# Last attention drain of a fused three-layer kernel: third projection chunk ahead of the gate, an earlier heads split, and the last spreading shared by two engines

### What does this kernel compute?

```python
# x (32, 32, 512); ctx_768 (32, 257, 384); 16 heads of 32; all float32
x = x + _L0_xattn_ref(_layernorm(x), ctx_768, mask, Wq, Wk, Wv, Wo)      # cross attention
x = x + _L0_attn_ref(_layernorm(x), Wq, Wk, Wv, Wo, bo)                  # self attention
x = x + _L0_ffn_ref(_layernorm(x), n1_w, qkv_w, o_w, n2_w, gate_w, up_w, down_w)
# inside _L0_ffn_ref:
def attn(x, qkv_w, o_w):                       # causal, 32 positions
    ...
    a = jax.nn.softmax(jnp.where(mask, -1000000000.0, a), axis=-1)
    out = jnp.einsum('bhqk,bhkd->bhqd', a, v).transpose(0, 2, 1, 3).reshape(b, s, d)
    return out @ o_w.T
def moe(x, gate_w, up_w, down_w):              # xf: the rows of x
    gp = jax.nn.softmax(xf @ gate_w.T, axis=-1)
    ew, _ = jax.lax.top_k(gp, K)
    ew = ew / (jnp.sum(ew, axis=-1, keepdims=True) + 1e-09)
    ef = jax.nn.silu(xf @ up_w.T) @ down_w.T
    return (ef * jnp.sum(ew, axis=-1, keepdims=True)).reshape(b, s, d)
x = x + attn(rmsnorm(x, n1_w), qkv_w, o_w)
x = x + moe(rmsnorm(x, n2_w), gate_w, up_w, down_w)
```

### What does the change do?

TensorE does chunk 2 of the projection's first two tiles before the gate logits instead of after the last attend. DVE splits the heads of group 14 before the end of group 15's softmax instead of after two low tiles. Group 15's probabilities are spread by Pool (two copies) and ACT (two copies) instead of by Pool alone (four), and the attend waits for both. On Pool the first half of unit 10's split moves from before group 14's spreading to after it.

```diff
@@ diagonal (Pool)
-                for b in range(4):
+                blocks = 2 if n == GROUPS - 1 else 4
+                for b in range(blocks):
...
-                    if b < 3:
+                    if b < blocks - 1:
@@ order on Pool
             diagonal(13)
-            low_unit(10, (0,))
             diagonal(14)
-            low_unit(10, (1,))
+            low_unit(10)
             diagonal(15)
@@ new on ACT
+            def half_diagonal(n):
+
+                act.wait_ge(pt_ready, n + 1)
+                act.wait_ge(at_full, n - 1)
+                for b in range(2, 4):
+                    rows = slice(32 * b, 32 * b + 32)
+                    last = act.activation(pt_diag[n % 2][rows, :, rows],
+                                          pr_t[n % 2][rows].rearrange("p (n i) -> p n i", i=SEQ), ACT.Copy)
+                last.then_inc(half_ready, 1)
@@ order on ACT
             high_tile(2, 0, 3)
+            half_diagonal(15)
             high_unit(11, (0,))
@@ last_drain (DVE)
                 low_tile(2, 0, 1)
+                low_attend(1, 1, 2)
                 softmax_end(1, 1, 3)
                 low_tile(2, 0, 2)
                 low_tile(2, 0, 3)
-                low_attend(1, 1, 2)
                 low_attend(1, 1, 3)
@@ attend_of (TensorE)
                 pe.wait_ge(diag_ready, n + 1)
+                if n == GROUPS - 1:
+                    pe.wait_ge(half_ready, 1)
@@ order on TensorE
             project(2, 1, 1, (1,))
+            project(2, 1, 0, (2,))
+            project(2, 1, 1, (2,))
             gate_logits(0)
             attend_of(1, 1, 3)
-            project(2, 1, 0, (2,))
-            project(2, 1, 1, (2,))
             project(2, 1, 0, (3,))
```

More of the change, by code:

```diff
@@ L304, in layer_program @@
         bo_added, z_ready = sem("bo_added"), sem("z_ready")
+        half_ready = sem("half_ready")
         top_ready, top_exp, weight_ready = sem("top_ready"), sem("top_exp"), sem("weight_ready")
```

### Where does the old version spend its time?

The page is one execution under the profiler, slowest core; times in us unless marked ns, Lnnn a source line. Parts: engine busy times, 40 slices in busy tenths (PEclk is TensorE's granted clock), DMA queues, the critical chain, the costliest instruction groups (busy, mean ns, idle before and its releaser), DMA issues.

```text
span 818.8 us, 18453 instructions
## 1 busy us (share of the span) xinstructions
PE 802.6 (98%) x7414; PEld 639.7 (78%) x7414; DVE 420.9 (51%) x922; ACT 319.2 (39%) x678; POOL 361.4 (44%) x268
## 2 busy tenths in 40 slices
PE   6999999999999999999999999999999999999998
PEld 5877777777777777777788778878886888888886
DVE  6633344443444433445846487467687684445151
ACT  4133333333333333343336335264263433426140
POOL 2514444444444443435555354534455574335320
PEclk9999999999999999999999999999999999999999
DMA  8103111111111111113311010201102232243301
GB/s 310 62 12 97 40 46 48 48 48 48 48 48 48 48 48 48 48 61 102 103 53 47 15 44 2 91 25 41 52 2 78 78 102 78 78 154 103 104 1 51
DMA packets 22205, 52.42 MB, mean 64 GB/s; under 512 B 3088, under 2 KB 9360, under 8 KB 22032
## 3 DMA queue, kind: packets, MB, share of 16 engines
q1 hardware_dynamic: 22160, 51.79, 19.3%
HBM read 49.61 MB, written 2.16 MB: 63 GB/s over the span
## 4 chain that ended last, share of the span: by engine, by line
PE 93%; POOL 2%; DVE 2%; DMA 1%; SPq 1%; issue 1%; ACT 0%; POOLq 0%; ACTq 0%
PE proj L133 23%; PE proj L135 21%; PE proj L134 21%; PE quad L133 5%; PE quad L135 5%; PE quad L134 5%; PE quad L1506 2%; PE quad L1453 2%; PE quad L1570 2%; PE quad L1580 2%; PE tr L1489 2%; PE quad L1489 2%; PE tr L1534 1%; DMA mask_raw<-in_mask 1%; POOL unit_hi L477 0%
## 5 line engine op out<-in xcount | busy, mean ns | idle before, releaser
L505 POOL TENSOR_TENSOR unit_lo<-raw,unit_hi 128x1024 fp32r<-128x1024 f32 x50 | 124.1, 2492 | 112.8 <-ACT unit_hi L730 112.1
L133 PE MATMUL proj<-unit_hi 128*128 128x512 f32 x378 | 154.7, 409 | 8.3 <-DVE unit_lo L1266 6.3
L135 PE MATMUL proj<-unit_hi,unit_lo 128*128 128x512 f32 x378 | 148.4, 393 | 0.0
L134 PE MATMUL proj<-unit_lo,unit_hi 128*128 128x512 f32 x378 | 148.0, 392 | 0.0
L133 PE MATMUL proj<-xt_s_hi,unit_hi 128*128 128x512 f32 x256 | 101.2, 395 | 0.0
L134 PE MATMUL proj<-xt_s_lo,unit_hi 128*128 128x512 f32 x256 | 99.8, 390 | 0.0
L135 PE MATMUL proj<-xt_s_hi,unit_lo 128*128 128x512 f32 x256 | 99.6, 389 | 0.0
L133 PEld LDWEIGHTS proj<-unit_hi 128*128 128x128 f32 x378 | 71.3, 189 | 34.3 <-issue 20.7
L135 PEld LDWEIGHTS proj<-unit_hi,unit_lo 128*128 128x128 f32 x378 | 71.2, 188 | 15.8
L134 PEld LDWEIGHTS proj<-unit_lo,unit_hi 128*128 128x128 f32 x378 | 71.4, 189 | 13.1
L692 ACT ACTIVATE probs<-probs,exp_bias 128x257 f32<-128x257 f32 x128 | 63.5, 500 | 30.5 <-DVE exp_bias L1001 30.5
(11 more groups left out here) (203 smaller groups left out, 1478.9 us busy)
## 6 DMA issues: line engine op xcount, KB each, us to landing
raw<-in_units SPq DMA_DIRECT2D x50, 512.0 KB, 3.7
res<-in_ctx_main SPq DMA_DIRECT2D x15, 768.0 KB, 4.4
x_raw<-in_x SPq DMA_DIRECT2D x8, 256.0 KB, 7.7
v_last_now<-vlast_scratch SPq DMA_DIRECT2D x64, 32.0 KB, 1.7
res<-in_x SPq DMA_DIRECT2D x2, 1024.0 KB, 6.1
out<-res SPq DMA_DIRECT2D x8, 256.0 KB, 3.2
mask_raw<-in_mask SPq DMA_DIRECT2D x16, 64.2 KB, 4.0
raw<-in_wq SPq DMA_DIRECT2D x1, 1024.0 KB, 8.6
```

Source lines behind the costliest of these rows:

```text
L133: pe.matmul(out, left[0], right[0], start=first, stop=False)
L134: pe.matmul(out, left[0], right[1], start=False, stop=False)
L135: return pe.matmul(out, left[1], right[0], start=False, stop=last)
L505: pool.tensor_tensor(lo[:, at, :], unit_raw[v], hi[:, at, :].bitcast(F32), ALU.subtract).then_inc(unit_ready, 1)
```

### How long did it take before?

| what | value |
|---|---|
| time, median of 3 | 820.05 us |
| time of the profiled execution | 820.65 us |
| span of the profiled execution | 818.8 us |
| PE busy | 802.6 us, 98% |
| DVE, ACT, POOL busy | 51%, 39%, 44% |
| chain that ended last | PE 93%; POOL 2%; DVE 2%; DMA 1% |
| last chunk-0 projection starts | 615.41 us |
| attend of group 14 on PE starts | 617.65 us |
| chunk-1 projections start | 619.84 us |
| gate logits start | 622.65 us |
| attend of group 15 starts | 625.62 us |
| chunk-2 projections start | 626.63 us |
| chunk-3 projections start | 628.14 us |

### What was expected?

The prediction took TensorE, busy 98% of the span, as the bound. Waits of 0.3 + 2.3 + 1.4 = 4.0 us against 1.85 + 0.1, 2.0 us more, with the clock likeliest halved again, gave 822.0 us, range 819.2 to 823.2.

### What happened to the run time?

New time over old: 1.0032, so close to no change.

The changed kernel takes 823.4 us (median, 821.36 to 824.06) against 820.05 us; the ratio, which goes by all seven runs of each kernel (means 823.10 and 820.50 us) and not by the medians, is 1.0032, with a 95% interval of 1.002 to 1.0043, which is 2.6 us (1.6 to 3.5). The profiled execution took 822.73 us with a span of 820.9 us, against 820.65 and 818.8.

What follows compares the result with a forecast made beforehand.

Steps and rivals of the forecast that it cites:

- The wait that was removed: Last drain: Pool spreads group 14's probabilities sooner, so the 1.85 us TensorE wait ahead of their attend shrinks to 0.3 us.
- The multiplication held by Pool: Softmax multiplication on DVE meets Pool's second split half, low tiles end near 623.4, and TensorE waits 2.3 us for the gate.
- The heads at the end: After the last attention, third chunks no longer cover the copy and split of its heads: 1.4 us more idle.
- The shared spreading: The last spreading, halved between two engines, ends under the gate and buys nothing.
- The clock: Half clock behind the old wait cost 1.7 us; likeliest the new 2.3 us wait halves the clock again.
- The sum: Last drain's TensorE waits: 0.3 + 2.3 + 1.4 = 4.0 us against 1.85 + 0.1, 2.0 us more.
- a drain in which the clock does not fall: Case where the new wait does not halve the clock: 1.7 us comes back and the sum is 0.3 us.

### Why was the prediction right, and where its account was not?

**The main cause.** The change made the kernel 0.32% slower (2.6 us of 820) because DVE finishes later what the gate logits wait for; TensorE idles 4.37 us in the last drain instead of 1.85. The gate logits need the low parts of all four transposed tiles (the low tiles), and on DVE the last two of them stand behind the normalising multiplication of the last softmax. Two parts of the change act on that chain, in opposite directions. With only the new order on Pool the multiplication slips in between the two halves of Pool's unit split and takes 0.78 us; in the kernel before it had been held by Pool and took 2.10. The gate starts 1.4 us earlier, TensorE idles 1.92 us, and the kernel is 0.15% faster than before (0.06 to 0.24). With group 14's heads split moved ahead of the end of the softmax as well, and nothing else, the multiplication starts 1.2 us later, falls into the second half of Pool's split and takes 1.89 us. The gate then starts 2.3 us later than with the order on Pool alone, 0.9 us later than before; TensorE idles 4.24 us, and the kernel is 0.34% slower than before (0.24 to 0.45). In the whole change the multiplication takes 1.94 us and the gate starts 0.93 us later than before.

**The wait that was removed.** The prediction let the attend of group 14 wait 0.3 us instead of 1.85 after Pool's reordering. It waited 0.38. But the gate does not hang on that attend: with the order on Pool alone 1.52 us of waiting came back ahead of the gate. What that move gained, 1.41 us in the drain, came from the multiplication, which was no longer held. The prediction has no term for this, since the heads split, moved as well, takes it away again.

**The multiplication held by Pool.** The prediction had it start behind the heads split, meet Pool's second half, bring the low tiles to an end 0.9 us later than before, and make the gate wait 2.3 us. It was held until 0.55 us after Pool's end, the low tiles ended 0.93 us later, counted from the first chunk-0 projection, and the gate waited 2.54. So the mechanism was the one that was forecast. This step was shown from both sides: with the second half of the unit split moved away the multiplication took 0.69 us, the gate's wait fell to 1.29 us, and the kernel lost only 0.08% (0.00 to 0.17) instead of 0.32%. The Trainium skill, in "SBUF — State Buffer", section "Who interferes with whom", says that a DVE instruction with two SBUF inputs contends with a GpSimd instruction that reads SBUF, and that the order of issue decides who blocks. The traces here agree on both counts: 0.69 us became 1.94 us with Pool first, and with DVE first the pair of Pool's splits took 5.15 us instead of 4.75.

**The heads at the end.** The prediction added 1.4 us, as the third chunks no longer cover the split of the last heads. The wait is there, 1.44 us. But moving the chunks is not what makes the kernel slower, as they shorten the gate's wait by as much: put back behind the last attend, they leave 4.23 us of idle time instead of 4.37, now 3.85 us of it ahead of the gate. They only moved the idle time. Some of it was covered when the gate, which needs the late tiles, changed places with the last attend, which does not: the idle time fell to 3.09 us and the loss to 0.07% (-0.01 to 0.16).

**The shared spreading.** It was said to end under the gate and to buy nothing. With Pool alone the four copies took 2.61 us instead of 1.26 for two, and both waits, 2.53 and 1.45 us, stayed.

**The clock.** The prediction counted the half clock behind the old wait as a cost of 1.7 us, and held it likeliest that the new wait halves the clock as well. The first was wrong: in the kernel before the half clock made TensorE's work 1.58 us longer, but the gate started 0.15 us behind its last tile, as in the other kernels, so at full clock TensorE would only have waited for it. The runs agree: on the chip with most of them, the 11 runs of the kernel before with a mean granted clock of 1.0 had spans of 818.05 us on average, the 10 with 0.998 had 818.19. The second did not happen in the profiled execution, where the clock was 1.00 all through the drain. It did with the same waits and only the shared spreading undone (0.50 behind a wait of 2.53 us), and there nothing hid it: the same stretch took 16.44 us instead of 14.95. The seven runs of the changed kernel had a mean granted clock of 0.9977; 29 runs of the kernel before, on that one chip, had 0.9990, which, as said, hardly shows in their length. As an estimate from these figures, the later gate's 0.93 us and at most (1 - 0.9977) x 821.3 = 1.9 us of clock make up to 2.8 us, against the 2.6 measured (1.6 to 3.5). Where the clock fell in the executions without a trace is not shown, so this split of the 2.6 us is inferred.

**The sum.** Predicted were 4.0 us of waits against 1.95, 2.0 us more and 822.0 us; measured were 4.37 against 1.85, 2.5 us more, and 2.6 us by the ratio (822.7 us). The median of the changed kernel's own runs, 823.4 us, lies 0.2 us above the range's end. Every term was short by 0.04 to 0.24 us, the gate's wait the most. For a drain in which the clock does not fall the prediction had 0.3 us more; the profile shows that case, and it was 0.94. That idle time and ratio agree so well is in part luck, since idle time alone does not give the time: with the order on Pool alone it rose by 0.07 us and the kernel became 1.2 us faster, and with the gate behind the last attend it rose by 1.24 us and the kernel lost 0.6.

### What carries over to other kernels?

Before an instruction is moved ahead on an engine, ask what it pushes back, and what that then meets on another engine: here a split of 0.69 us, with the wait for its input, delayed a multiplication that Pool can hold by 1.2 us, enough to be held. When a wait is removed, follow the next consumer: the stretch gets shorter only as far as that consumer's producer gets earlier, here 1.4 us with the order on Pool alone. Work that merely changes places with a wait, as chunk 2 did, only moves the idle time. And before a price is put on a lowered clock, compare the end of the next producer with the start of its consumer: 1.58 us of slower work cost nothing here, because the consumer would have waited as long. A change of several parts is best tried part by part, since here one part was a gain of 0.15% and another a loss of 0.49% on top of it (from 0.9985 to 1.0034).

### What did the runs show of the hardware that was not expected?

- The same multiplication of 128x512 took 0.69 us with Pool idle, 0.78 us when it got in between two of Pool's splits, and 1.89 to 2.10 us when it came beside one (2.10 in the kernel before, 1.94 in the changed one, 1.89 with the order on Pool and the heads split alone). With the new order on Pool, the earlier heads split delayed its start by 1.2 us and its end by 2.3 us.
- TensorE's granted clock after a wait differs between executions with waits of the same length: it fell from full to half behind 1.85 us in the kernel before and behind 2.53 us with the spreading undone, and stayed full behind 2.54 us in the changed kernel; it fell in both profiles that waited 3.85 us. Each fall made TensorE's work in the stretch 1.4 to 2.4 us longer. In the kernel before this was hidden, as the low tiles ended only 0.15 us ahead of the gate; in the others it made the stretch longer.
